# Routing iterations written out beside the last phase of the main loop, and the gathered attention's weights split beside the search for the largest scores

## The chip, the cores and the metric

The kernel runs on one core of one Trainium2 chip. The metric is the device time of one execution in microseconds (us), the median over the runs; lower is better. The engines are named as in the profile: PE (TensorE), DVE (VectorE), ACT (ScalarE), POOL (GpSimd), SP (SyncE, which issues the DMAs here).

## What is computed

The reference is one transformer block on 32 sequences of 512 tokens, 256 wide. First comes full attention (16 heads of 16, LoRA weights), a residual and a layer norm, giving `x`. Then a feed-forward part with two branches: a light one (attention in windows of 64 tokens, 8 heads of 64) and a heavy one (full attention between 128 chosen query tokens and 256 chosen key tokens). NQ is 128, NKV 256, of 512 tokens. The tokens are chosen by a router, and this is the part that matters here:

```python
def route(x, routing_token, num_tokens):
    s = jnp.einsum('bnd,rd->brn', x, routing_token).reshape(x.shape[0], x.shape[1])
    logk = jnp.log(min(num_tokens * FETCH, float(n)))
    def body(ab, _):
        a, bb = ab
        a = EPS * (logk - jax.nn.logsumexp((s + bb) / EPS, axis=-1, keepdims=True))
        bb = -jax.nn.relu(s + a)
        return ((a, bb), None)
    (a, bb), _ = jax.lax.scan(body, (zeros, -s), None, length=50)
    scores = jnp.exp((s + a + bb) / EPS)
    sel_scores, sel_idx = jax.lax.top_k(scores, num_tokens)
light = local_attn(_ln(x, ln_w, ln_b), Wqkv, Wout_l)
sq, iq = route(x, rt_q, NQ)
skv, ikv = route(x, rt_kv, NKV)      # 256 of 512
heavy = heavy_attn(x[br, iq], x[br, ikv], skv, ...) * sq[..., None]
```

The output is the layer norm of `x + light + out`, where `out` holds `heavy` at the chosen tokens and a constant vector elsewhere.

## The kernel before, in words

The program is one straight list of instructions per engine, with semaphores between the engines. Five pieces follow each other.

**Weights of the first part** (lines 201 to 337) are loaded and prepared.

**The main loop** (`run`, line 339) is written out in 34 phases, p = -2 to 33. Phase p does the scores of sequence p's first attention ("cur"), and, for sequence p - 1, everything up to the light branch ("prev"): the output projection, the layer norm, the two routing dot products `s` (line 731, written to `route_d` in HBM at line 424), the windowed attention; the last projection of the light branch (`lz`, line 865) falls into the next phase ("tail"). A phase has 64 steps, numbered 4m + k. What PE, ACT and DVE each do in a step is fixed by `tiles_of` (line 60); each engine goes through the same steps in its own queue, in order. PE fills one of three rotating PSUM banks per tile, and waits until the tile three places back has been taken. In steps 26 to 57 the windowed attention goes through four pairs of heads, eight steps to a pair: scores `S` (PE line 824, maxima on DVE line 654, exponentials on ACT line 542), the normalising on POOL (lines 510 and 513), transposes `T` (PE line 846, copied out by DVE line 695 and ACT line 594) and the product `O` (PE line 857, copied out by ACT line 596). Phase p = 32 has no "cur" work left: it holds only "prev" of the last sequence. Phase 33 holds only its `lz` tiles and the write of `light_d`. An all-engine barrier ends the loop.

**The routing** (block at line 928) reads the dot products of all 32 sequences and both routers back as one tile of 64 rows by 512 (`s_r`, line 932). DVE and ACT then pass a turn to and fro: DVE makes `low = min(s, na)` and `nm` (lines 970 and 971), ACT makes the exponential with its sum and the logarithm (lines 944 and 946), DVE makes the new `na` (line 973). The first iteration of the reference is put into the start value of `na`, and the other 49 are a hardware loop on both engines (`Fori`, lines 942 and 969). Then DVE finds the 128th and 256th largest value with 32 pairs of `max` and `match_replace` (lines 989 and 991), ranks the chosen tokens, and PE transposes the ranks.

**The heavy weights** (block at line 1065): seven DMAs on SP, copies to the high part on ACT (line 1081), the low part as a difference on DVE (lines 1092 and 1095).

**The heavy stage** (`run_heavy`, line 1107) goes through the sequences again and is not touched.

Of the kernel before, what the change touches and what calls it, by code (L numbers as in the profile page):

```python
# [6 lines left out]
F32 = mybir.dt.float32  # L7
BF16 = mybir.dt.bfloat16
F32R = mybir.dt.float32r
HI, LO = 0, 1  # L10
# [4 lines left out]
P = 128  # L15
NB = 32
# [80 lines left out]


# [27 lines left out]
def block_kernel(nc, x, xT, wq, wk, wv, wo, aq, ak, av, ao, bq_, bk_, bv_, bo_,  # L126
# [3 lines left out]
    with ctx:  # L130
# [123 lines left out]

        with ExitStack() as c1:
            def sb1(name, shape, dt=F32):
                return c1.enter_context(nc.sbuf_tensor(name, shape, dt))
            xT_s = [sb1(f"xT_s{n}", [P, C, S]) for n in range(2)]
# [80 lines left out]
            def run(phases):  # L339
# [30 lines left out]
                with nc.Block() as block:  # L370
                    @block.sync
                    def _(sp):
                        for f, (p, par, has) in enumerate(phases):
# [48 lines left out]
                            if "prev" in has:  # L422
                                sp.wait_ge(*taken(f, "rt"))
                                sp.dma_start(seq(route_d, p - 1).rearrange("a r s -> (a r) s"), rsT).then_inc(s_route_out, 16)
                            if "prev" in has:
                                sp.wait_ge(s_xn, 2 * T * (prevs + 1))
                                sp.dma_start(seq(norm_d, p - 1).rearrange("a p e -> (a p) e"),
                                             rms[:, :, :].rearrange("p t e -> p (t e)")).then_inc(s_norm_out, 16)
# [87 lines left out]
                    def _(act):  # L516
                        for f, (p, par, has) in enumerate(phases):
# [28 lines left out]

                            for m in range(16):
                                for k in range(4):
# [56 lines left out]
                                    if "prev" in has and (m, k) in ((4, 2), (4, 3), (5, 0), (5, 1)):  # L605
# [6 lines left out]
                                                             scale=sc[:, 7, t:t + 1]).then_inc(s_xn, 1)  # L612
                            if "cur" in has:
                                heads_out(3)

                    @block.vector
                    def _(dve):
# [7 lines left out]
                        for f, (p, par, has) in enumerate(phases):  # L625
# [10 lines left out]

                            for m in range(16):
                                for k in range(4):
# [88 lines left out]
                                    if "prev" in has and 11 <= 4 * m + k < 11 + 2 * T:  # L727
# [5 lines left out]
                                            op0=ALU.mult, op1=ALU.add, accum_out=rs[:, r, t:t + 1]).then_inc(s_rt, 1)  # L733

                    @block.tensor
                    def _(pe):
# [171 lines left out]
                      ("xT", -2, NB - 4))  # L908
# [4 lines left out]
        r_in = sem("r_in"); r_init = sem("r_init"); r_t = sem("r_t"); r_e = sem("r_e"); r_l = sem("r_l"); r_a = sem("r_a")  # L913
        r_dve = sem("r_dve"); r_score = sem("r_score"); r_T = sem("r_T"); r_end = sem("r_end"); r_slot = sem("r_slot")
        r_top = sem("r_top"); r_key = sem("r_key")
        R = 2 * NB
        with ExitStack() as c2:
            def sb2(name, shape, dt=F32):
                return c2.enter_context(nc.sbuf_tensor(name, shape, dt))
            s_r = sb2("s_r", [R, S]); low = sb2("low", [R, S]); e_r = sb2("e_r", [R, S])  # L920
            one = sb2("one", [R, S]); key = sb2("key", [R, S]); work = sb2("work", [R, 2, S])
            gt = sb2("gt", [R, S]); eq = sb2("eq", [R, S]); cum = sb2("cum", [R, S]); mask = sb2("mask", [R, S])
            slot = sb2("slot", [R, S]); score = sb2("score", [R, S]); inv = sb2("inv", [R, S])
            top = sb2("top", [R, 2, 8])
            logk = sb2("logk", [R, 1]); room = sb2("room", [R, 1]); kk = sb2("kk", [R, 1]); thr = sb2("thr", [R, 1])
            smax = sb2("smax", [R, 1]); na = sb2("na", [R, 1]); nm = sb2("nm", [R, 1]); se = sb2("se", [R, 1])
            ln = sb2("ln", [R, 1]); cnt = sb2("cnt", [R, 1])
            with nc.Block() as block:
                @block.sync
                def _(sp):  # L930
                    for r in range(2):
                        sp.dma_start(s_r[r * NB:(r + 1) * NB, :],
                                     route_d[:, r * T:(r + 1) * T, :].rearrange("b t s -> b (t s)")).then_inc(r_in, 16)
                    sp.wait_ge(r_slot, 1)
                    sp.dma_start(slot_d, slot[:, :]).then_inc(r_end, 16)
                    sp.wait_ge(r_end, 16)

                @block.scalar
                def _(act):

                    nc.scalar.preload_act_table_set("natural_log_exp_and_others")
                    with act.Fori(0, ITERS - 1) as i:
                        act.wait_ge(r_t, i * 2 + 2)
                        nc.scalar.activation(e_r[:, :], low[:, :], ACT.Exp, bias=nm[:, 0:1], accum_out=se[:, 0:1]).then_inc(r_e, 1)
                        act.wait_ge(r_e, i + 1)
                        nc.scalar.activation(ln[:, :], se[:, :], ACT.Ln).then_inc(r_l, 1)
                    act.wait_ge(r_key, 1)
                    nc.scalar.activation(score[:, :], low[:, :], ACT.Exp).then_inc(r_score, 1)

                @block.vector  # L950
                def _(dve):
                    n_dve = [0]

                    def link(ins):
                        n_dve[0] += 1
                        ins.then_inc(r_dve, 1)
                        dve.wait_ge(r_dve, n_dve[0])

                    for r, k in ((0, NQ), (NB, NKV)):
                        nc.vector.memset(logk[r:r + NB, :], math.log(min(k * 9.0 / 8.0, S))).then_inc(r_init, 1)  # L960
                        nc.vector.memset(kk[r:r + NB, :], float(k)).then_inc(r_init, 1)

# [518 lines left out]
```

## Time and profile before

| | us |
|---|---|
| median of 3 runs | 4965.06 (4962.95 to 4969.4) |
| the profiled execution | 4952.39 |
| its span in the trace | 4950.7 |
| mean granted TensorE clock, as a share of 2.4 GHz | 0.961 |
| PE busy / DVE busy / ACT busy / POOL busy | 4320.9 / 3104.4 / 2535.9 / 1281.8 |

Starts in the trace count from the start of the span. A row of the timeline gives start, length, engine, line, operation and tiles, how often, and in brackets the idle time of that engine just before, with what ended it. Lengths of two instructions on one engine overlap a little, so the distance of two starts is the better measure of what one costs. Of TensorE's clock the profile gives the granted share: 1.00 is 2.4 GHz and 0.50 is 1.2 GHz.

### The profile page before, as it was taken

How to read it: one execution, taken by the hardware profiler on the slowest of the kernel's cores; microseconds unless marked ns; L12 is line 12 of the kernel's file. 1: busy time of each engine (PE TensorE's matmuls, PEld its weight loads, DVE VectorE, ACT ScalarE, POOL GpSimd, SP SyncE). 2: the span in 40 equal slices, each digit the busy share in tenths (PEclk: the TensorE clock that was granted, in tenths of full speed). 3: DMA queues.
4: the chain of work that ended last, by engine and by line, in shares of the span. 5: the costliest groups of instructions: out<-in, count | busy, mean ns of one | idle time of the engine just before them, and what ended most of it. 6: DMA issues, size and time to landing. Idle time of an engine off the chain costs nothing. (4 is left out here: it accounts for less than half of the span.)

```text
span 4950.7 us, 77232 instructions
## 1 busy us (share of the span) xinstructions
PE 4320.9 (87%) x27192; PEld 2662.4 (54%) x27192; DVE 3104.4 (63%) x6178; ACT 2535.9 (51%) x5404; POOL 1281.8 (26%) x1361
## 2 busy tenths in 40 slices
PE   3799999999999999999999999999998308999998
PEld 1355555555555555555555555555555207888887
DVE  3666666666666666666666666666663365666666
ACT  0455555555555555555555555555555413444443
POOL 1122222222222222222222222222221103444343
PEclk8899999999999999999999999999999759999998
DMA  3222211222111221122211222211200001222121
GB/s 108 74 69 72 65 61 61 65 67 68 62 61 61 66 70 61 61 71 72 65 61 61 64 69 66 64 61 61 63 23 18 6 21 60 75 75 75 61 75 60
DMA packets 192660, 307.37 MB, mean 62 GB/s; under 512 B 40416, under 2 KB 80288, under 8 KB 192288
## 3 DMA queue, kind: packets, MB, share of 16 engines
q1 hardware_dynamic: 192288, 302.48, 19.4%
q8 instruction: 225, 3.69, 0.3%
q14 instruction: 147, 1.20, 0.1%
HBM read 182.52 MB, written 117.70 MB: 61 GB/s over the span
## 5 line engine op out<-in xcount | busy, mean ns | idle before, releaser
L643 DVE TENSOR_REDUCE nmax<-PS 128x2 f32<-128x1024 f32 x1024 | 1252.1, 1223 | 703.1 <-PE PS L895 702.6
L554 ACT ACTIVATE probs<-PS 128x1024 f32<-128x1024 f32 x1024 | 1048.6, 1024 | 563.1 <-PE PS L882 559.8
L510 POOL TENSOR_TENSOR pl_own<-pl_own,recl 128x768 f32<-128x768 f32 x192 | 281.8, 1468 | 1164.1 <-DVE recl L705 1164.1
L882 PE MATMUL PS<-qs,ks 50*128 50x512 f32 x2048 | 516.5, 501 | 28.5 <-ACT probs L554 25.3
L749 PE MATMUL PS<-probs,vx 128*17 128x512 f32 x4096 | 540.3, 599 | 0.0
L895 PE MATMUL PS<-ks,qs 48*128 48x512 f32 x2048 | 441.4, 426 | 66.5 <-DVE nmax L643 47.7
L542 ACT ACTIVATE pl_own<-PS,nml 128x256 f32<-128x256 f32 (+1 forms) x768 | 337.9, 451 | 118.2 <-DVE nml L654 69.4
L882 PEld LDWEIGHTS PS<-qs,ks 50*128 50x128 f32 x2048 | 192.1, 184 | 361.5 <-issue 253.7
L857 PEld LDWEIGHTS PS<-qk,vl 128*64 128x64 f32 x2560 | 186.9, 136 | 192.7 <-ACT qk L594 170.5
L857 PE MATMUL PS<-qk,vl 128*64 128x256 f32 (+3 forms) x2560 | 223.0, 319 | 74.5 <-ACT qk L594 74.1
L196 PE MATMUL PS<-xlT,wl 128*128 128x512 f32 x512 | 226.3, 442 | 68.5 <-DVE xlT L711 68.5
L1236 ACT ACTIVATE ph<-PS,nmh 128x257 f32<-128x257 f32 x256 | 118.5, 476 | 313.1 <-DVE nmh L1267 313.1
L846 PE MATMUL PS<-ident,pl_own 128*128 128x128 f32 x1344 | 230.7, 288 | 46.6 <-ACT xn L542 31.1
L895 PEld LDWEIGHTS PS<-ks,qs 48*128 48x128 f32 x2048 | 198.7, 190 | 129.7 <-DVE nmax L643 88.9
L846 PEld LDWEIGHTS PS<-ident,pl_own 128*128 128x128 f32 x1344 | 139.9, 140 | 212.7 <-ACT xn L542 111.7
L485 POOL TENSOR_TENSOR xn<-xn,b_o 128x1024 f32<-128x1024 f32 x32 | 75.7, 2365 | 627.3 <-DMA xn<-in_x_dram 627.3
L865 PE MATMUL PS<-wlo,qkl 128*128 128x256 f32 x1024 | 234.6, 382 | 0.8 <-ACT qkl L596 0.8
L510 POOL TENSOR_TENSOR xn<-xn,recl 128x768 f32<-128x768 f32 x64 | 93.9, 1467 | 521.7 <-DVE recl L705 521.7
L586 ACT ACTIVATE qkl<-PS 128x512 f32<-128x512 f32 x128 | 76.6, 599 | 268.0 <-PE PS L198 267.9
L824 PE MATMUL PS<-qkl 64*128 64x256 f32 x1536 | 208.8, 376 | 0.0
L865 PEld LDWEIGHTS PS<-wlo,qkl 128*128 128x128 f32 x1024 | 189.5, 190 | 34.7 <-DVE x L698 10.7
L198 PE MATMUL PS<-xlT,wl 128*128 128x512 f32 x512 | 207.3, 405 | 0.0
(231 smaller groups left out, 8958.4 us busy)
## 6 DMA issues: line engine op xcount, KB each, us to landing
parts_d<-parts SPq DMA_DIRECT2D x256, 256.0 KB, 2.0
qs<-parts_d SPq DMA_DIRECT2D x768, 64.0 KB, 2.2
ks<-parts_d SPq DMA_DIRECT2D x768, 64.0 KB, 2.2
xT_s<-in_xT_dram SPq DMA_DIRECT2D x32, 512.0 KB, 3.7
xn<-in_x_dram SPq DMA_DIRECT2D x32, 512.0 KB, 3.8
norm_d<-xn SPq DMA_DIRECT2D x32, 512.0 KB, 2.6
light_d<-x SPq DMA_DIRECT2D x32, 512.0 KB, 3.1
norm<-norm_d SPq DMA_DIRECT2D x32, 512.0 KB, 4.8
```

Of the source, the lines that this page charges most:

```text
L196: nc.tensor.matmul(out_, a(LO), b(HI), start=start, stop=False)
L510: nc.gpsimd.tensor_tensor(wide, wide, recl[:, h, 0:3].rearrange("p (j a) -> p j a", a=1) .broadcast_to([P, 3, 2 * P]), ALU.mult).then_inc( ...
L542: ins = nc.scalar.activation(to[:, 2 * P * j:2 * P * j + wide], b[:, 2 * P * (j % 2):2 * P * (j % 2) + wide], ACT.Exp, bias=nml[:, h, j:j ...
L554: nc.scalar.activation(probs[:, 2 * (n % 3):2 * (n % 3) + 2, :], PS[:, 2:4, :], ACT.Exp).then_inc(s_p, 1)
L643: nc.vector.reduce_max(top[:, u // 2 % 4, u % 2, :], PS[:, 0:2, :], AX.X, negate=True).then_inc(s_max, 1)
L749: ins = nc.tensor.matmul(PS[32 * r:32 * r + W1, PV_BANK, :], vx[par][:, t, 4 * hg + r, :], probs[:, 2 * ((32 * curs + 2 * m + r // 2) % 3) ...
L824: ins = nc.tensor.matmul(into[r][:, at_], q[r][:, j * P - WIN:j * P + WIN], k[r][:, (j - 1) * P:(j + 1) * P], start=False, stop=True, skip ...
L846: ins = nc.tensor.transpose(b[:, at_ * P:(at_ + 1) * P], piece, ident[:, :])
L857: ins = nc.tensor.matmul(b[D2 * r:D2 * r + D2, first:last], vl[:, kb, D2 * (2 * n + r):D2 * (2 * n + r + 1)], pTl[:, from_:from_ + last - ...
L865: ins = nc.tensor.matmul(b[:, E * (t % 2):E * (t % 2) + E], alT[:, m, t * P:(t + 1) * P], wlo[:, m, :], start=m == 0, stop=m == M2 - 1)
L882: ins = nc.tensor.matmul(PS[:, 2 + a, :], ks[par][rows, slot, t * P:(t + 1) * P], qs[par][rows, slot, :], start=True, stop=True)
L895: ins = nc.tensor.matmul(PS[:, a, :], qs[1 - par][rows, slot, t * P:(t + 1) * P], ks[1 - par][rows, slot, :], start=True, stop=True)
```

## The change

1. The routing turns leave their own block. A new piece "route" is in phase p = 32 alone. `turns(step)` deals 50 turns to the steps 24 to 63: one in each step, and two in each fourth (27, 31, ... 63). They stand behind the tiles of their step, in the queues of DVE and of ACT, written out, without a hardware loop. Turn 0 takes the maximum first; each later one begins with `na`. There are 50 turns where the loop had 49, so the recurrence runs once more.
2. The read-back of the dot products is issued by SP in phase 32, behind the write of the last sequence's and ahead of the write of `norm_d`. `s_r`, `low` and `e_r` are views of the two `xT_s` buffers, which now outlive the main loop. The load of the activation table goes to ACT's start of phase 32, the small memsets to DVE's.
3. The rest of the routing (the last `na`, the search, the ranks, the transposes) and the loading and splitting of the heavy weights become one block. SP issues the seven weight DMAs first and then waits for the ranks; ACT copies the high parts and then makes the scores; the low parts are made by POOL instead of DVE.

```diff
+ROUTE_FROM = 24
+def turns(step):
+    first, last = (max(0, (at_ - ROUTE_FROM) * ITERS // (64 - ROUTE_FROM)) for at_ in (step, step + 1))
+    return range(first, last)
...
+        xT_s = [sb(f"xT_s{n}", [P, C, S]) for n in range(2)]
+        s_r, low, e_r = xT_s[0][0:R, 0, :], xT_s[0][0:R, 1, :], xT_s[1][0:R, 0, :]
...
+                            if "route" in has:
+                                sp.wait_ge(s_route_out, 16 * (prevs + 1))
+                                for r in range(2):
+                                    sp.dma_start(s_r[r * NB:(r + 1) * NB, :],
+                                                 route_d[:, r * T:(r + 1) * T, :].rearrange("b t s -> b (t s)")).then_inc(r_in, 16)
...
+                            def balance(i):
+                                act.wait_ge(r_t, 2 * i + 2)
+                                nc.scalar.activation(e_r, low, ACT.Exp, bias=nm[:, 0:1], accum_out=se[:, 0:1]).then_inc(r_e, 1)
+                                act.wait_ge(r_e, i + 1)
+                                nc.scalar.activation(ln[:, :], se[:, :], ACT.Ln).then_inc(r_l, 1)
+                            if "route" in has:
+                                nc.scalar.preload_act_table_set("natural_log_exp_and_others")
...
+                            def balance(i):
+                                if i == 0:
+                                    dve.wait_ge(r_init, 6)
+                                    dve.wait_ge(r_in, 32)
+                                    link(nc.vector.reduce_max(smax[:, :], s_r, AX.X))
+                                else:
+                                    dve.wait_ge(r_l, i)
+                                    nc.vector.tensor_scalar(na[:, :], ln[:, :], nm[:, 0:1], logk[:, 0:1], ALU.subtract,
+                                                            ALU.subtract).then_inc(r_a, 1)
+                                    dve.wait_ge(r_a, i)
+                                nc.vector.tensor_scalar(low, s_r, na[:, 0:1], None, ALU.min).then_inc(r_t, 1)
+                                nc.vector.tensor_scalar(nm[:, :], smax[:, :], na[:, 0:1], -1.0, ALU.min, ALU.mult).then_inc(r_t, 1)
...
+                                    if "route" in has:
+                                        for i in turns(4 * m + k):
+                                            balance(i)
...
-                      ("xT", -2, NB - 4))
+                      ("xT", -2, NB - 4), ("route", NB, NB))
...
-                    with act.Fori(0, ITERS - 1) as i:
...
-                    with dve.Fori(0, ITERS - 1) as i:
...
-                    for n, (src, dst) in enumerate(zip(w_in, (whk, whv, who))):
-                        dve.wait_ge(h_whi, n + 1)
-                        nc.vector.tensor_tensor(dst[:, LO, :, :], src[:, :, :], dst[:, HI, :, :], ALU.subtract)
...
+                        for n, (src, dst) in enumerate(zip(w_in, (whk, whv, who))):
+                            pool.wait_ge(h_whi, n + 1)
+                            nc.gpsimd.tensor_tensor(dst[:, LO, :, :], src[:, :, :], dst[:, HI, :, :], ALU.subtract)
```

The order of PE's instructions is the same in both programs. The first place is DVE in phase 32, the pair of heads of steps 42 to 49; before, its rows were these (654, 651 and 652 are maxima of `S`, 695 copies of `T`, 705 the reciprocals):

```order
L654 TENSOR_REDUCE nml<-PS 128x2 x2
L695 COPY qk<-PS 128x512
L651 TENSOR_REDUCE nml<-PS 128x1
L652 TENSOR_REDUCE nml<-PS 128x1
L651 TENSOR_REDUCE nml<-PS 128x1
L652 TENSOR_REDUCE nml<-PS 128x1
L695 COPY qk<-PS 128x512
L705 RECIPROCAL recl<-suml 128x8
```

Now the first half of such a pair reads so (678 is `na`, 681 `low`, 682 `nm`; 706 is the old 654 and 747 the old 695):

```order
L706 TENSOR_REDUCE nml<-PS 128x2 x2
L678 TENSOR_SCALAR na<-ln,nm,logk 64x1
L681 TENSOR_SCALAR xT_s<-xT_s,na 64x512
L682 TENSOR_SCALAR nm<-smax,na 64x1
L747 COPY qk<-PS 128x512
L678 TENSOR_SCALAR na<-ln,nm,logk 64x1
L681 TENSOR_SCALAR xT_s<-xT_s,na 64x512
L682 TENSOR_SCALAR nm<-smax,na 64x1
L678 TENSOR_SCALAR na<-ln,nm,logk 64x1
L681 TENSOR_SCALAR xT_s<-xT_s,na 64x512
L682 TENSOR_SCALAR nm<-smax,na 64x1
```

Every tile that DVE takes now has a turn in front of it that waits for ACT, and every turn has tiles in front of it that wait for PE.

The second place is ACT, at the end of one pair and the start of the next (624 copies `T`, 571 and 573 are the turn's exponential and logarithm, 626 copies `O`, 563 are the exponentials of `S`), as it is now:

```order
L624 ACTIVATE qk<-PS 128x384
L571 ACTIVATE xT_s,se<-xT_s,nm 64x512
L573 ACTIVATE ln<-se 64x1
L626 ACTIVATE qkl<-PS 128x512
L571 ACTIVATE xT_s,se<-xT_s,nm 64x512
L573 ACTIVATE ln<-se 64x1
L563 ACTIVATE pl_own,suml<-PS,nml 128x256 x2
L571 ACTIVATE xT_s,se<-xT_s,nm 64x512
L573 ACTIVATE ln<-se 64x1
```

Before, the two copies and the exponentials stood next to each other; now one turn lies between the last `T` and `O`, and one between `O` and the next `S`.

The third place is POOL in the joined block, which gets these rows behind its old ones:

```order
L1101 MEMSET null_col 128x4
L1106 TENSOR_TENSOR whk<-w_in_k,whk 128x1024
L1106 TENSOR_TENSOR whv<-w_in_v,whv 128x1024
L1106 TENSOR_TENSOR who<-w_in_o,who 128x1024
L1109 TENSOR_TENSOR kh<-null_col,kh 128x4x2 x2
```

They were on DVE before, at lines 1087, 1092 and 1095, behind the whole search.

## Rows read from the trace of the kernel before

**Rows 1.** The page: granted TensorE clock in 40 slices of 124 us.

```profile
PEclk8899999999999999999999999999999759999998
```

**Rows 2.** Windows by stage: length, busy us and instructions per engine, clock, DMA.

```profile
3785.00:3837.00 52.00, 37.67 (x185) 28.65 (x185) 16.40 (x48) 14.55 (x26) 7.67 (x11) 0.84 0.08 31
3837.00:3881.00 44.00, 30.93 (x254) 20.72 (x252) 17.32 (x39) 21.47 (x78) 14.44 (x16) 1.00 0.00 1
3881.00:3893.00 12.00, 7.14 (x32) 6.00 (x32) 1.48 (x5) 0.16 (x1) 0.00 (x0) 1.00 0.11 44
3893.00:4012.00 119.00, 0.00 (x0) 0.00 (x0) 43.65 (x153) 50.95 (x148) 0.00 (x0) 0.50 0.01 1
4012.00:4073.00 61.00, 1.12 (x8) 0.93 (x8) 56.56 (x117) 0.63 (x1) 0.00 (x0) 0.50 0.01 2
```

**Rows 3.** Timeline of DVE: the loop's last turn and its exit.

```profile
4009.42 0.27 DVE L973 TENSOR_SCALAR na<-ln,nm,logk 64x1 f32<-64x1 f32 x1 [1.12 <-ACT ln L946]
4010.07 0.48 DVE L970 TENSOR_SCALAR low<-s_r,na 64x512 f32<-64x512 f32 x1 [0.39 <-DVE na L973]
4011.79 0.27 DVE L973 TENSOR_SCALAR na<-ln,nm,logk 64x1 f32<-64x1 f32 x1 [1.12 <-ACT ln L946]
4012.26 0.48 DVE L977 TENSOR_SCALAR low<-s_r,na 64x512 f32<-64x512 f32 x1 [0.21 <-DVE na L973]
```

**Rows 4.** Waits of engines in the window of the loop: total us, times, longest.

```profile
ACT e_r L944 <- DVE nm L971: 66.3, 49, 2.7
DVE na L973 <- ACT ln L946: 54.8, 49, 1.1
```

**Rows 5.** Timeline of DVE: start and end of the stretch that the turns move into.

```profile
3836.70 0.69 DVE L688 TENSOR_SCALAR qkl<-PS 128x512 f32<-128x512 f32 x1 [0.67 <-PE PS L198]
...
3888.28 0.69 DVE L698 TENSOR_TENSOR x<-PS,x 128x512 f32<-128x512 f32 x1 [2.76 <-PE PS L865]
3892.90 0.06 DVE L960 MEMSET logk<- 32x1 f32 x1 [3.92 <-PEq L905]
...
3895.33 0.68 DVE L967 TENSOR_REDUCE smax<-s_r 64x1 f32<-64x512 f32 x1 [1.50 <-DMA s_r<-route_d]
```

**Rows 6.** Timeline of SP: the two writes of phase 32.

```profile
3830.15 0.29 SPq L424 DMA_DIRECT2D route_d<-oT  x1
3833.64 0.32 SPq L427 DMA_DIRECT2D norm_d<-xn  x1
```

**Rows 7.** Timeline of PE and ACT: one O, the next S, and the last O's copy.

```profile
3863.68 1.74 PE L857 MATMUL PS<-qk,vl 128*64 128x192 f32 x20 [0.73 <-ACT qk L594]
3865.59 1.03 PE L824 MATMUL PS<-qkl 64*128 64x256 f32 x8
...
3880.36 0.60 ACT L596 ACTIVATE qkl<-PS 128x512 f32<-128x512 f32 x1 [1.92 <-PE PS L857]
```

**Rows 8.** Windows of the main loop's start, columns as in rows 2.

```profile
100.00:150.00 50.00, 20.49 (x55) 7.62 (x55) 29.69 (x30) 1.35 (x2) 0.00 (x0) 0.51 0.24 64
```

**Rows 9.** One line's instructions: lengths in ns, least/median/most.

```profile
L711 DVE TENSOR_TENSOR xlT<-oT,xlT x64: 681/1049/1629, 249.4 to 3821.9; 128x512 fp32r<-128x512 f32 x64
L1347 DVE TENSOR_SCALAR outb<-sums,mv,sc x128: 405/490/559, 4156.1 to 4946.2; 128x256 f32<-128x256 f32 x128
L510 POOL TENSOR_TENSOR pl_own<-pl_own,recl x192: 1466/1467/1470, 285.5 to 3875.0; 128x768 f32<-128x768 f32 x192
L1196 POOL TENSOR_TENSOR nsplit<-norm,nsplit x32: 2341/2362/2371, 4092.6 to 4865.7; 128x1024 fp32r<-128x1024 f32 x32
```

**Rows 10.** Timeline of DVE: from the last copy of the routing to the heavy stage.

```profile
4072.41 0.41 DVE L1012 COPY scoreT<-PS 128x256 f32<-128x256 f32 x1
4073.39 0.06 DVE L1087 MEMSET null_col<- 128x4 f32 x1 [0.57 <-PEq L928]
4084.23 1.22 DVE L1092 TENSOR_TENSOR whk<-w_in_k,whk 128x1024 fp32r<-128x1024 f32 x1 [10.78 <-ACT whk L1081]
...
4088.18 0.24 DVE L1313 COPY cols<-slotT 128x4 f32<-128x4 f32 x2 [0.30 <-PEq L1065]
```

More of the change, by code:

```diff
@@ L247, in _ @@
                     dve.wait_ge(s_ready, 1)
+        R = 2 * NB
+        xT_s = [sb(f"xT_s{n}", [P, C, S]) for n in range(2)]
+        s_r, low, e_r = xT_s[0][0:R, 0, :], xT_s[0][0:R, 1, :], xT_s[1][0:R, 0, :]
+        logk = sb("logk", [R, 1]); kk = sb("kk", [R, 1]); na = sb("na", [R, 1]); nm = sb("nm", [R, 1])
+        smax = sb("smax", [R, 1]); se = sb("se", [R, 1]); ln = sb("ln", [R, 1])
+        r_in = sem("r_in"); r_init = sem("r_init"); r_t = sem("r_t"); r_e = sem("r_e"); r_l = sem("r_l"); r_a = sem("r_a")
+        r_dve = sem("r_dve"); r_score = sem("r_score"); r_T = sem("r_T"); r_end = sem("r_end"); r_slot = sem("r_slot")
+        r_top = sem("r_top"); r_key = sem("r_key")
         with ExitStack() as c1:
@@ L257, in sb1 @@
                 return c1.enter_context(nc.sbuf_tensor(name, shape, dt))
-            xT_s = [sb1(f"xT_s{n}", [P, C, S]) for n in range(2)]
             qk32 = sb1("qk32", [P, 2 * C, S])
@@ L635, in parts_of_max @@
                                 return nc.vector.tensor_tensor(shift[:, 1, :], rows, shift[:, 0, :], ALU.subtract)
+                            def balance(i):
[10 more added lines that the diff above has]
+                                nc.vector.tensor_scalar(nm[:, :], smax[:, :], na[:, 0:1], -1.0, ALU.min, ALU.mult).then_inc(r_t, 1)
+                            if "route" in has:
+                                for r, k in ((0, NQ), (NB, NKV)):
+                                    nc.vector.memset(logk[r:r + NB, :], math.log(min(k * 9.0 / 8.0, S))).then_inc(r_init, 1)
+                                    nc.vector.memset(kk[r:r + NB, :], float(k)).then_inc(r_init, 1)
+                                    nc.vector.memset(na[r:r + NB, :], math.log(S) - math.log(min(k * 9.0 / 8.0, S))).then_inc(r_init, 1)
                             for m in range(16):
@@ L733, in _ @@
                                             op0=ALU.mult, op1=ALU.add, accum_out=rs[:, r, t:t + 1]).then_inc(s_rt, 1)
+                                    if "route" in has:
+                                        for i in turns(4 * m + k):
+                                            balance(i)
                     @block.tensor
@@ L907, in block_kernel @@
             pieces = (("load", -2, NB - 3), ("next", -1, NB - 2), ("cur", 0, NB - 1), ("prev", 1, NB), ("tail", 2, NB + 1),
-                      ("xT", -2, NB - 4))
+                      ("xT", -2, NB - 4), ("route", NB, NB))
             run([(p, p % 2, tuple(piece for piece, first, last in pieces if first <= p <= last)) for p in range(-2, NB + 2)])
         slotT = sb("slotT", [P, T, 2 * NB]); scoreT = sb("scoreT", [P, T, 2 * NB])
-        r_in = sem("r_in"); r_init = sem("r_init"); r_t = sem("r_t"); r_e = sem("r_e"); r_l = sem("r_l"); r_a = sem("r_a")
```

224 lines of the change are left out of this document (97 added, 127 removed).

## The prediction

> **What bounds the kernel now.** I read the clock's slices first, to find where the kernel is not bound by PE. The 40 slices show 0.9 or more nearly everywhere and a hole in slices 32 and 33 [rows 1]. The windows by stage say what lies there [rows 2]: from 3837 to 3881 the windowed attention of the last sequence, in which DVE is busy 17.3 of 44 us and ACT 21.5; then the `lz` tiles, the write and the barrier; then 119 us of routing turns in which PE does nothing, DVE is busy 43.7 and ACT 51.0; then 61 us of search, almost all of it DVE. The change touches only these stages and the 15 us behind them.
>
> In the turns no engine is the bound: they hand a value to and fro. The waits show it [rows 4]: ACT stood idle for DVE 66.3 us in all and DVE for ACT 54.8 us, 49 times each. One turn is 2.37 us, from one `na` at 4009.42 to the next at 4011.79 [rows 3]. So a second piece of work can run in the gaps, if it asks for no more than about 1.1 us of DVE and 1.0 us of ACT per turn. The attention of rows 2 asks for 17.3 and 21.5 us, against 50 turns: 0.35 and 0.43 us each. By room alone it fits.
>
> **Cost of a turn written out.** In the loop `low` starts 0.65 us after `na` starts; at the exit, with no way back to the loop's head, 0.47 us after it [rows 3]. `na` itself is 0.27 long. Without a hardware loop the distance lies between 0.30 (its length and a short hand-over) and 0.47. I take 0.30, since the exit still passes the loop's own branch. A turn is then 2.37 - 0.35 = 2.02 us; the other end, 2.19, would add 48 x 0.17 = 8 us and is kept for the range.
>
> **The path before.** I measure from the moment at which DVE is through with the tile of step 24, 3836.70 + 0.69 = 3837.39 [rows 5], to the last `low` at 4012.26 [rows 3]: 174.9 us.
>
> **The path after.** Turn 0 starts at the same moment if its data are there. SP writes the dot products at 3830.15 and is next needed at 3833.64 for `norm_d` [rows 6]. The read of `s_r` in the trace ended DVE's wait at 3895.33, 2.4 us after the block's first instruction at 3892.90 [rows 5]. With a like time for the write the data land at about 3830.15 + 2.4 + 2.5 = 3835.1, before 3837.39, so this costs nothing, and the write of `norm_d`, queued behind it, is not held either. Then:
>
> - the maximum, 0.7 us, and 48 turns of 2.02 us up to the last copy of O (two more turns stand behind it in step 63): 97.7 us.
> - D, what the tiles add to the chain of turns. Where a tile's wait fits beside the other engine's half of the turn it costs nothing. The places where it does not are those at which PE needs long between two tiles: O and then the next S. In the trace O is 1.74 us and from its start to the end of S it is 2.9 us [rows 7]. Count from the end of ACT's copy of the last T, at 0. ACT's next exponential would be due at 2.02, but the copy of O (0.6) stands ahead of it: O is full at 1.8, so it starts 0.4 late. DVE's maxima of S begin at 3.0 and end at 4.2, where `na` was due at 3.5: 0.7 more. That is 1.1 us for each of three such places, and about 2.5 us for the rest (the last projections, the second scores): D = 5.8 at 2.4 GHz. At 1.2 GHz O takes 3.5 and S is full at 6.0; the two delays become 2.1 and 2.0, and D = 3 x 4.1 + 2.5 = 14.8.
> - Which clock? PE's 30.9 us of work [rows 2] are spread over more than twice the time, a busy share near 0.3. At the main loop's start PE was busy 20.5 of 50 us and was granted 0.51 throughout [rows 8]. So I take D nearer the slow end, 11 us.
> - behind the copy of O: in the trace from 3880.36 + 0.60 [rows 7] to the end of `z` at 3888.97 [rows 5], 8.0 us, which hides the last two turns (4.0 us). The `lz` matmuls in it are 7.14 us at 1.00 [rows 2]; if the clock is low when they start and rises on the way I estimate 2.4 us more (the other ends are 0 and 7.1).
> - from 3888.97 to the next block's first instruction 3.9 us as before [rows 5], then the memset of `one` and the last `na`, 0.8 us. The read-back and the maximum are no longer here.
>
> Together 97.7 + 11 + 8.0 + 2.4 + 3.9 + 0.8 = 123.8 us, against 174.9: a gain of 51.1. The fiftieth turn is in the sum.
>
> **POOL beside DVE.** In the stretch POOL now normalises while `low` runs, which reads and writes 512 values in SBUF. Two rows show DVE beside POOL [rows 9]: a two-input operation is 0.68 us at least, 1.05 in the median and 1.63 at most; a one-input one (as `low` is) 0.41, 0.49 and 0.56. There are 16 POOL operations of 1.47 us; some dozen `low` fall beside one. At 0.1 us each that is 1 us, which I take; the two-input row gives up to 12 x 0.9 = 11 us, as the other end. This leaves 50 us.
> The Trainium skill (SBUF — State Buffer, "SBUF: two separate sides") says that DVE in a two-port mode and POOL hold a shared pair of ports by an exclusive lock for the whole instruction, the other being blocked. The longest L711 in rows 9 agrees with it, the one-input row hardly does; by the rule each `low` waits for what is left of a 1.47 us operation, and the sum would be about 8 us higher.
>
> **The weights.** From the block boundary at 4073.39 to the heavy stage's first DVE row at 4088.18 there are 14.8 us in which only DMAs, ACT and DVE's splits run [rows 10]. Joined with the search, this goes: the loads took until 4083 (about 10 us from their first issue), ACT needs about 4 us, and POOL's three differences are 2.36 us each by a row of the same size and kind [rows 9]. All of it ends some 20 us into a search of 57 us [rows 2]. The search's operations are waited for by nobody but themselves; SP has no other work there; the ranks' write stands behind the seven DMAs in SP's queue but comes 40 us after them. What could be lost is 7 us, if POOL's three operations held the search for their full length; I take 0, as `max` and `match_replace` have one input. Gain 14.8 us.
>
> The moved table load is on ACT at the start of phase 32, where ACT has nothing to do before its first copy; the six memsets lie beside a wait of DVE.
>
> **Sum.** 50 + 14.8 = 65 us. The profiled execution took 4952.39 us and would take 4887.4. It is 12.7 us below the median of 4965.06; the forecast for the median is 4965 - 65 = **4900 us**, 1.3% less. A measurement of this kernel can tell about 0.2% (10 us) from no change.
>
> **Rivals.**
> - *The clock stays high.* For it: through 3837 to 3881 the grant was 1.00 with PE at 70% [rows 2]. Against: rows 8. Then D is 5.8 and `lz` costs nothing more: 7.6 us better, with no POOL cost 8.6, so 4891 us. Chance 0.17.
> - *POOL holds `low`* for its whole operation. For it: the longest of L711. Against: L1347. About 8 us more, 4908 us; this is what the Trainium skill's rule would make of it. Chance 0.12.
> - *The weights do not get out of the way*, so that the second part does not do what it says: ACT or POOL finish late, or the block's start is pushed by the seven issues. Against: 40 us of room. 4915 us. Chance 0.05.
> - *The hand-over convoy*, slower than before. Both queues are in order, so one tile that PE has not filled stops the turn, the stopped turn stops the next take, and this stops PE, three banks on. If nothing overlaps, the 50 turns (102 us) and the attention with `lz` (51.6 us) add up, with 4.7 us behind them: 158 us. With PE at 1.2 GHz its 38 us of work [rows 2] double: 196 us, and with POOL's 16 long operations and their 16 short ones (30 us) in line as well 226 us, against 174.9. Less 14.8 for the weights this is 36 us slower, 5001 us. It decides from the point where a turn takes more than (174.9 + 14.8 - 8.0 - 2.4 - 3.9 - 0.8 - 0.7) / 48 = 3.6 us on average. Against it: the tiles need well under half of the gaps. Chance 0.02; with half of its price the change would be within 0.2%, 0.03.
>
> **How the numbers follow.** The forecast has 0.61, the rivals 0.17, 0.12, 0.05, 0.02 and 0.03. The range reaches down to the high clock and a few us for the runs' own spread, 4887, and up to a slow clock throughout (D 14.8, `lz` 7.1: 8.5 us) with half of the dearer turn (4) and the POOL end by the rule (7): 4920. Faster by over 0.2%: 0.95; within 0.2%: 0.03; slower: 0.02.
>
> **What would show it.** The turns' `low` to `low` distance at 2.0 where no tile stands between (if 2.2, the turn is mis-sized). From the `low` of turn 0 to that of turn 48 about 108 us. The granted clock of that stretch between 0.5 and 0.8, and the late starts of `na` and of the exponential behind S and O alone. `low` at 0.48 to 0.6 us beside POOL. The first row of the heavy stage about 1 us behind the last copy of the ranks, and POOL's last difference some 20 us into the search. The prediction is wrong if the turns average over 2.5 us, if the clock is at 1.00 in the stretch, or if the search is longer than 57 us.

## The result, and the profile after

The changed kernel took 4894.6 us in the median of 4 runs (4882.3 to 4904.07), the kernel before 4964.85 us (4962.95 to 4969.4, 4 runs). The ratio is 0.9852 with a 95% interval of 0.9827 to 0.9876: 70 us, or 1.5%, faster. The profiled execution of the changed kernel took 4882.3 us, with a span of 4880.6.

The windows by stage of the changed kernel (length; busy us of PE, PEld, DVE, ACT, POOL; granted clock; DMA share, GB/s), which answer to [rows 2]:

```profile
3785.00:3832.00 47.00, 32.94 (x172) 25.56 (x166) 15.35 (x53) 13.87 (x25) 6.80 (x9) 0.85 0.11 37
3833.00:3941.00 108.00, 46.19 (x248) 29.80 (x246) 61.61 (x183) 68.25 (x222) 16.10 (x16) 0.64 0.00 1
3941.00:3951.30 10.30, 9.03 (x32) 7.37 (x32) 2.98 (x8) 2.34 (x7) 0.00 (x0) 0.79 0.00 0
3951.30:3956.10 4.80, 0.00 (x0) 0.00 (x0) 0.76 (x3) 0.00 (x0) 0.59 (x5) 0.94 0.27 109
3956.10:4017.20 61.10, 1.11 (x8) 0.93 (x8) 56.55 (x117) 3.67 (x6) 7.29 (x5) 0.50 0.15 43
```

The 44 us of attention and the 119 us of turns are now one stage of 108 us, in which no engine is busy for more than two thirds. PE's share of it is 0.43, and the granted clock fell from 1.00 to 0.64 of 2.4 GHz. The `lz` tiles behind it take 9.03 us of PE instead of 7.14.

The timeline of DVE at both ends of that stage and at the end of the joined block (start, length, engine, line, operation, tiles, idle before and its releaser) answers to [rows 3, 5, 10]:

```profile
3832.51 0.67 DVE L675 TENSOR_REDUCE smax<-xT_s 64x1 f32<-64x512 f32 x1
3833.21 0.48 DVE L681 TENSOR_SCALAR xT_s<-xT_s,na 64x512 f32<-64x512 f32 x1
...
3950.52 0.69 DVE L750 TENSOR_TENSOR x<-PS,x 128x512 f32<-128x512 f32 x1 [2.76 <-PE PS L920]
3955.27 0.48 DVE L1051 MEMSET one<- 64x512 f32 x1 [4.06 <-PEq L960]
3955.79 0.27 DVE L1054 TENSOR_SCALAR na<-ln,nm,logk 64x1 f32<-64x1 f32 x1
3956.09 0.48 DVE L1056 TENSOR_SCALAR xT_s<-xT_s,na 64x512 f32<-64x512 f32 x1
...
4016.24 0.41 DVE L1091 COPY scoreT<-PS 128x256 f32<-128x256 f32 x1
4017.19 0.24 DVE L1326 COPY cols<-slotT 128x4 f32<-128x4 f32 x2 [0.54 <-PEq L1017]
```

The maximum starts without any wait for data. From the end of step 24's tile (3832.59) to the last `low` it is now 123.5 us, against 174.9: 51.4 us less. From the last `low` to the heavy stage's first DVE row it is 61.1 us instead of 75.9: 14.8 less. The two spans differ by 70.1: of the rest, 4.8 us were gained ahead of step 24, where both programs have the same instructions but for the read-back's issue, the table load and six short memsets, and 0.9 was lost in the heavy stage. This part is taken to be spread and not the change: in the 14 traces of this study step 24 ends between 3832.4 and 3855.8, and the changed kernel's four executions have spans of 4880.6, 4886.8, 4899.0 and 4902.4 at mean clocks of 0.965, 0.963, 0.959 and 0.958. What follows is therefore read by stage.

One place of the changed kernel's timeline shows what the prediction had mis-seen. DVE first, from the reciprocals of step 48 to the next pair's maxima:

```profile
3899.80 0.20 DVE L757 RECIPROCAL recl<-suml 128x8 f32<-128x8 f32 x1 [1.91 <-ACT pl_own L563]
3899.92 0.22 DVE L678 TENSOR_SCALAR na<-ln,nm,logk 64x1 f32<-64x1 f32 x1
3900.18 1.66 DVE L681 TENSOR_SCALAR xT_s<-xT_s,na 64x512 f32<-64x512 f32 x1
3901.76 0.20 DVE L682 TENSOR_SCALAR nm<-smax,na 64x1 f32<-64x1 f32 x1
3903.07 0.26 DVE L678 TENSOR_SCALAR na<-ln,nm,logk 64x1 f32<-64x1 f32 x1 [1.12 <-ACT ln L573]
3903.37 0.48 DVE L681 TENSOR_SCALAR xT_s<-xT_s,na 64x512 f32<-64x512 f32 x1
...
3905.16 1.29 DVE L706 TENSOR_REDUCE nml<-PS 128x2 f32<-128x512 f32 x2 [1.19 <-PE PS L879]
3906.37 0.26 DVE L678 TENSOR_SCALAR na<-ln,nm,logk 64x1 f32<-64x1 f32 x1
```

POOL beside it:

```profile
3900.09 1.47 POOL L531 TENSOR_TENSOR pl_own<-pl_own,recl 128x768 f32<-128x768 f32 x1 [19.39 <-DVE recl L757]
```

And PE at the same place, O and the next scores (answers to [rows 7]):

```profile
3900.29 3.25 PE L912 MATMUL PS<-qk,vl 128*64 128x192 f32 x20 [5.63 <-ACT qk L624]
3903.47 0.61 PE L874 MATMUL PS<-far,halves 64*128 64x512 bf16 x2
3903.88 1.25 PE L879 MATMUL PS<-qkl 64*128 64x256 f32 x8
```

Three things stand there. The reciprocals come ahead of the step's turn in DVE's queue and wait for ACT's exponentials of S, so this `na` starts 0.9 us late. The `low` behind it takes 1.66 us instead of 0.48: it started 0.09 us after POOL's multiplication, which the same reciprocals had released, and ended 0.28 us after it. And O takes 3.25 us instead of 1.74: PE had been idle for 5.63 us, and the clock granted from 3900.30 to 3903.50 is 0.50, which is 1.2 GHz. DVE then waits 1.19 us for S.

The lengths of all 50 of the turns' `low` (least, median, most in ns), against [rows 9]:

```profile
L681 DVE TENSOR_SCALAR xT_s<-xT_s,na x50: 477/478/1658, 3833.2 to 3943.2; 64x512 f32<-64x512 f32 x50
```

Exactly four, one behind each of the four reciprocals, are at 1.66 us, the other 46 at 0.48. The Trainium skill (SBUF — State Buffer, "SBUF: two separate sides") has this, for a DVE operation in a two-port mode, as an exclusive lock for the whole instruction, held by whichever of the two starts first. The four rows agree with it: each of these `low` starts behind POOL's operation and ends 0.28 us behind its end.

The distance of one turn's `low` from the next is 2.02 us wherever no other work makes the turn wait. What single turns have beyond this ("excess") was taken from the starts of the 50 `low` in each trace. In the changed kernel it is 11.0 us over the 48 turns up to the last O: 4 x 0.87 at the reciprocals, 4 x 1.18 at the held `low`, 1.17 + 1.27 behind O at the next S and 0.13 behind the third O at the copy of T, 0.25 elsewhere.

### The profile page after: what moved, and what is told of

The parts are those of the page before. It is cut to its first block and busy times, and to the rows that moved or that the text cites. A ratio compares the mean times of both kernels' runs of the same rounds, so it can differ in the third digit from the quotient of the medians.

```text
span 4880.6 us, 76833 instructions
## 1 busy us (share of the span) xinstructions
PE 4339.8 (89%) x27192; PEld 2672.7 (55%) x27192; DVE 3103.3 (64%) x6175; ACT 2532.9 (52%) x5407; POOL 1289.9 (26%) x1367
## 5 line engine op out<-in xcount | busy, mean ns | idle before, releaser
L920 PEld LDWEIGHTS PS<-wlo,qkl 128*128 128x128 f32 x1024 | 190.9, 191 | 35.6 <-DVE x L750 10.8
```

The costliest lines, as they stand in the source:

```text
L920: ins = nc.tensor.matmul(b[:, E * (t % 2):E * (t % 2) + E], alT[:, m, t * P:(t + 1) * P], wlo[:, m, :], start=m == 0, stop=m == M2 - 1)
```

## The experiments

The experiments were timed in three groups, each beside the kernel before: its median was 4957 us for the first four, 4960 (one run) for *join_unrolled*, *both_free*, *warm* and *warm_free*, and 4962 for the last four. "Stretch" is from the end of step 24's tile to the last `low`: 174.9 before, 123.5 in the changed kernel.

**The two halves of the change apart.** *join_only* has only the joined block, with the old hardware loop in it; *turns_only* has only the turns in phase 32, with the weights in their own block and split by DVE as before.

```diff
-                      ("xT", -2, NB - 4), ("route", NB, NB))
+                      ("xT", -2, NB - 4))
...
+                        with dve.Fori(0, ITERS - 1) as i:
```

> The second part alone: the routing keeps its hardware loop of 49 turns in a block of its own place, but the weights are loaded and split (low parts on POOL) in that block. If the two parts are independent: 4965 - 14.8 = 4950 us, from the last low to the heavy stage's first row 61.1 us as in the changed kernel (75.9 before), a turn 2.37 us. Rival (the joined block gains only because the turns have left it, or the seven loads hold the read-back of s_r): less than 10 us gained, over 4955.

> The first part alone: turns in phase 32, weights in a block of their own behind the search, low parts on DVE. If the parts are independent: the changed kernel's time plus 14.8 us, about 4909 us, with the stretch from the tile of step 24 to the last low at 123.5 us as in the changed kernel (174.9 before). Rival (the parts share something): not within 5 us of 4909.

*turns_only* took 4909.57 us (ratio 0.9894, 0.9878 to 0.9911), its stretch is 123.6 us and the part behind the last `low` 75.9, as before: that half is as expected. *join_only* took 4945.71 us (0.9979, 0.9962 to 0.9995), 11.5 us less than the kernel before in its group and not 14.8; by stage its joined block gave 75.9 - 65.1 = 10.8 us. DVE's timeline shows where the 4 us are, at the head of the search:

```profile
4019.82 0.68 DVE L1078 SCALAR_TENSOR_TENSOR key<-xT_s 64x512 f32<-64x512 f32 x1
4020.53 2.46 DVE L1080 TENSOR_SCALAR work<-key 64x512 f32<-64x512 f32 x1
4023.02 2.44 DVE L1081 COPY key<-work 64x512 f32<-64x512 f32 x1
4025.50 0.69 DVE L1087 MAX8 top<-work 64x8 f32<-64x512 f32 x1
4026.22 0.08 DVE L1089 MATCH_VALUE_LOAD work<-top,work 64x8 f32 x1
4026.30 0.67 DVE L1089 MATCH_REPLACE8 work<-top,work 64x512 f32<-64x512 f32 x1
```

with POOL's three differences beside them:

```profile
4019.93 2.78 POOL L1125 TENSOR_TENSOR whk<-w_in_k,whk 128x1024 fp32r<-128x1024 f32 x1 [119.66 <-ACT whk L1045]
4022.68 2.51 POOL L1125 TENSOR_TENSOR whv<-w_in_v,whv 128x1024 fp32r<-128x1024 f32 x1
4025.15 2.52 POOL L1125 TENSOR_TENSOR who<-w_in_o,who 128x1024 fp32r<-128x1024 f32 x1
```

In this kernel the split waits for ACT, which has 49 turns in front of the copies, and so begins with the search. The two short one-input operations take 2.46 and 2.44 us instead of 0.42 each, one behind each of POOL's first two; `max` and `match_replace` keep their 0.69 and 0.67 beside the third. In the changed kernel the same three differences lie further on, beside the pairs alone:

```profile
3957.89 0.42 DVE L1062 COPY key<-work 64x512 f32<-64x512 f32 x1
...
3965.85 0.69 DVE L1068 MAX8 top<-work 64x8 f32<-64x512 f32 x1
3966.57 0.08 DVE L1070 MATCH_VALUE_LOAD work<-top,work 64x8 f32 x1
3966.65 0.67 DVE L1070 MATCH_REPLACE8 work<-top,work 64x512 f32<-64x512 f32 x1
```

```profile
3966.64 2.36 POOL L1106 TENSOR_TENSOR whk<-w_in_k,whk 128x1024 fp32r<-128x1024 f32 x1 [10.94 <-ACT whk L1036]
```

There they cost nothing. The weights' 14.8 us thus came whole because the loads, issued at the block's start, took 10 us, and that kept POOL off the search's first two operations. What was held and what was not differs in pace: the held operations do 512 values in 0.42 to 0.48 us when alone, `max` and `match_replace` need 0.69 and 0.67 for as many.

**The hardware loop by itself.** *join_unrolled* is *join_only* with the 49 turns written out:

```diff
-                        with dve.Fori(0, ITERS - 1) as i:
+                        for i in range(ITERS - 1):
```

> The joined block alone (nothing moved into phase 32), as in the run join_only, but with the 49 turns written out instead of a hardware loop. Theory: a turn is 2.02 us as in the changed kernel instead of 2.37, so that the turns take 49 x 0.35 = 17 us less: low 0 to low 48 about 97 instead of 114. Rival (the 0.35 us come from what surrounds the turns in phase 32, or from the address of the tiles): 114.

It took 4927.17 us in its one run. The distance from the first `low` to that of turn 48 is 96.96 us (114.05 in *join_only*), 2.02 a turn at every place:

```profile
3940.75 0.26 DVE L1072 TENSOR_SCALAR na<-ln,nm,logk 64x1 f32<-64x1 f32 x1 [1.12 <-ACT ln L1041]
3941.05 0.48 DVE L1069 TENSOR_SCALAR xT_s<-xT_s,na 64x512 f32<-64x512 f32 x1
3941.45 0.20 DVE L1070 TENSOR_SCALAR nm<-smax,na 64x1 f32<-64x1 f32 x1
3942.77 0.27 DVE L1072 TENSOR_SCALAR na<-ln,nm,logk 64x1 f32<-64x1 f32 x1 [1.12 <-ACT ln L1041]
```

So 17 of the 51 us are the loop's, and would have come without moving anything; the overlap with the attention gave the other 34.

**The stalls in the turns taken away.** *no_norm* leaves out the last sequence's normalising, so POOL holds nothing, and the wait at the reciprocals stays. *recip_after_turn* puts the turn of the steps 32, 40, 48 and 56 ahead of the reciprocals in DVE's queue:

```diff
+                                    early = "route" in has and 4 * m + k in (32, 40, 48, 56)
+                                    if early:
+                                        for i in turns(4 * m + k):
+                                            balance(i)
                                     if "prev" in has and 4 * m + k in (32, 40, 48, 56):
```

> The changed kernel with POOL's normalising of the windowed attention cut to one column in phase 32 alone (the last sequence's weights are left unnormalised; 32 operations of 1.47 and 0.4 us become 32 of about 0.2 us). If POOL holds low: all 50 low take 0.48 us (four took 1.66), and the stretch from low of turn 0 to low of turn 48 is 107.95 - 4 x 1.18 = 103.2 us. Rival (the four long low wait for something that the reciprocal or na does on DVE itself): still 1.66 four times, the stretch within 1 us of 107.95.

> The changed kernel with DVE's order turned round in steps 32, 40, 48 and 56: the turn first, then the reciprocal that waits for ACT's exponentials and releases POOL. Theory (D is mostly this place: 0.92 us of waiting in the reciprocal and 1.18 us of low held by POOL, four times): low of turn 0 to low of turn 48 falls from 107.95 by 4 x 2.1 = 8.4 us, or by 3.7 at least if POOL now holds the next low instead; 99.5 to 104.3 us. The prediction's account (D is mostly O and the next S, 12 of 15 us): within 2 us of 107.95.

*no_norm* took 4881.82 us (0.9846, 0.9825 to 0.9868), *recip_after_turn* 4888.43 us (0.9853, 0.9837 to 0.987). In *no_norm* all 50 `low` are 477 to 480 ns, so it is POOL that holds them. In *recip_after_turn* the wait at the reciprocals is gone and, since POOL now starts behind the turn's `low`, so is nearly all of the hold: the longest `low` is 675 ns. Both edits were expected to shorten low 0 to low 48 by 3.7 us or more, and both missed: it is 107.6 and 107.5 us against 107.95, and the stretch is 123.3 us in both, 0.2 less than in the changed kernel. The excess moved: DVE's waits for the next S (1.19 us above) are now

```profile
3882.21 1.29 DVE L710 TENSOR_REDUCE nml<-PS 128x2 f32<-128x512 f32 x2 [2.89 <-PE PS L883]
3906.03 1.29 DVE L710 TENSOR_REDUCE nml<-PS 128x2 f32<-128x512 f32 x2 [2.69 <-PE PS L883]
```

in *no_norm*, and in *recip_after_turn*

```profile
3887.94 1.29 DVE L706 TENSOR_REDUCE nml<-PS 128x2 f32<-128x512 f32 x2 [3.91 <-PE PS L883]
3911.89 1.29 DVE L706 TENSOR_REDUCE nml<-PS 128x2 f32<-128x512 f32 x2 [3.59 <-PE PS L883]
```

O starts when ACT has copied the last T, and the next S when O is done, whatever the turns did in between. The theory that came out of this: two chains run side by side from that copy, the turns with their stalls and PE with O and S mostly at 1.2 GHz, and the later one counts.

**Both chains.** *both_free* has both edits of above. *warm* keeps PE's clock up by matmuls that fill its idle time in phase 32, into a bank that nobody reads; *warm_free* has all three edits.

```diff
+                                if "route" in has and (kind == "O" or kind == "S" and not n % 2):
+                                    for _ in range(12):
+                                        nc.tensor.matmul(PS[:, PV_BANK, :], wl[:, HI, 0, 0:P], wl[:, HI, 0, 0:S], start=True, stop=True)
```

> In phase 32 the turn of the reciprocal steps stands ahead of the reciprocals, and the last sequence's probabilities are not normalised (that part is left out), so that neither the reciprocal's wait for ACT nor a hold by POOL is left in the turns. Theory (D, the 10.3 us over 48 turns of 2.02, is set by PE's O and the next S at a low clock, and the other stalls lay in its shadow): from the low of turn 0 to that of turn 48 it stays at 107 to 108 us, the excess now in three waits of DVE for S of 3 to 4 us each. Rival (the stalls add up one by one): 107.9 - 8.2 = 99.8 us.

> The changed kernel with twelve matmuls of 512 columns (0.23 us each at 2.4 GHz) put ahead of each O and each scores tile of phase 32, into an unused bank, where PE stood idle for 4 to 6 us. Theory (PE idles ahead of O, so the clock is at 1.2 GHz when O starts, 3.25 us instead of 1.74): the granted clock of the stretch goes from 0.63 to over 0.9, O takes 1.74 us, the lz tiles 7.1 instead of 9.0 us. The reciprocals' waits and the POOL holds stay (8.2 us), and the 2.4 us of excess at O and S go: low 0 to low 48 about 105.5, end of the last write of z 8.0 instead of 9.9 us behind the copy of O, together about 4.3 us less. Rival (the clock does not matter for the turns): 107.9, and only the 1.9 us of lz. Rival (the added matmuls are in the way of tiles): more than 108.

> Both edits together (the last sequence is not normalised; that part is left out). Theory (two chains of about equal length run side by side, so both have to go): low 0 to low 48 is 97 plus three times up to 1.1 us for O and S, 99 to 101 us, and with lz at the high clock the stretch from the end of step 24's tile to the last low goes from 123.5 to about 114. Rival (the turn order, not PE's speed, sets the wait for S): low 0 to low 48 stays at 106 to 108.

These three were run once each (4880.11, 4886.68 and 4884.87 us) and are read from their traces. *both_free* is between the two expectations: 105.7 us from low 0 to low 48 and an excess of 8.8 us, 8.3 of it at the waits behind O (3.09, 3.15, 2.09). *warm* missed: 111.7 us, the rival in which the matmuls are in the way. Where a scores tile follows an O at once, PE is not idle ahead of it, and the twelve matmuls put 2.9 us between them. *warm_free* missed for the same reason (106.8 us, excess 4.54 and 4.30 at S). So the matmuls were left out there:

```diff
-                                if "route" in has and (kind == "O" or kind == "S" and not n % 2):
+                                if "route" in has and (kind == "O" or kind == "S" and n % 4 == 2):
```

> As the run warm, but without the twelve matmuls ahead of those scores tiles that follow an O at once, where they cost 3.0 us of PE's path; they stay ahead of O and of each pair's second scores, where PE is idle. Theory: the two long waits of the run warm lose 3.0 us and vanish or nearly do (4.2 to about 1.2, 2.3 to 0), the reciprocals' waits and the POOL holds stay at 8.2 us: low 0 to low 48 105.5 to 106.5 us against 107.9 in the changed kernel, lz in between 7.1 and 9.0: 1 to 4 us less than the changed kernel in all. Rival (the matmuls ahead of O are in the way too): 108 or more.

> The same, with the turns ahead of the reciprocals and the last sequence not normalised (that part is left out). Theory (PE's O and next S at 1.2 GHz, and the reciprocal's wait with POOL's hold, are two chains side by side, each of which hides most of the other): excess over 48 turns of 2.02 us is 11.0 in the changed kernel, 10.7 with one chain's cause gone, 8.8 with both causes of the turns' chain gone, and now 3 to 5 us, so low 0 to low 48 100 to 102 us. Rival (something else keeps S late, as the order of the copies of T on ACT): 105 or more.

*warm_early* took 4884.61 us (0.9842, 0.9821 to 0.9863). Its low 0 to low 48 is 106.7 us, `lz` takes 7.14 us at 1.00, and the stretch is 120.3: 3.2 less than in the changed kernel, within the 1 to 4 us expected. *warm_early_free* (one run, 4900.85 us, of which 3855.8 lie ahead of the end of step 24) gives 103.5 us and an excess of 6.5: below all others, but not the 3 to 5 expected. PE's rows of it say why:

```profile
3898.45 3.26 PE L923 MATMUL PS<-qk,vl 128*64 128x192 f32 x20 [3.53 <-ACT qk L628]
3901.64 0.61 PE L885 MATMUL PS<-far,halves 64*128 64x512 bf16 x2
3902.04 1.85 PE L890 MATMUL PS<-qkl 64*128 64x256 f32 x8
...
3922.57 1.74 PE L923 MATMUL PS<-qk,vl 128*64 128x192 f32 x20 [1.03 <-ACT qk L628]
3924.25 0.39 PE L885 MATMUL PS<-far,halves 64*128 64x512 bf16 x2
3924.47 1.03 PE L890 MATMUL PS<-qkl 64*128 64x256 f32 x8
```

The matmuls failed to keep the first O warm (it is still at 1.2 GHz, behind 3.53 us of idleness), but not the second. With no other stall in the turns, this one kernel shows the price at both clocks: DVE waited 4.05 us for S behind the first and 1.23 behind the second, and the excess is 4.13 at 1.2 GHz, and 1.31 and, behind the third O, 0.50 at 2.4 GHz. The excess of the six kernels side by side, in us:

| kernel | at the reciprocals and just behind | behind O | elsewhere | sum |
|---|---|---|---|---|
| changed kernel | 8.2 | 2.6 | 0.2 | 11.0 |
| *no_norm* | 3.5 | 7.0 | 0.2 | 10.7 |
| *recip_after_turn* | 0.7 | 9.8 | 0.2 | 10.6 |
| *both_free* | 0.5 | 8.3 | 0 | 8.8 |
| *warm_early* | 8.2 | 1.3 | 0.2 | 9.7 |
| *warm_early_free* | 0.6 | 5.9 | 0 | 6.5 |

Sorted by place instead of by kind, the same traces show which chain counts. There are four pairs of heads, and so four places with a reciprocal. At the first no O stands in front of the next S; at the second and third O and the next S follow, at the fourth O and the copy of a T. In brackets stands the time from the start of O to DVE's first maximum of S, where that maximum waited for PE.

| kernel | first | second | third | fourth |
|---|---|---|---|---|
| changed kernel | 2.05 | 3.21 (4.50) | 3.31 (4.87) | 2.18 |
| *no_norm* | 0.86 | 3.82 (5.11) | 3.61 (5.20) | 2.15 |
| *recip_after_turn* | 0.39 | 4.06 (5.37) | 3.74 (5.33) | 2.15 |
| *both_free* | 0.21 | 3.17 (4.46) | 3.24 (4.80) | 2.17 |
| *warm_early* | 2.06 | 3.32 (4.59) | 2.07 (no wait) | 2.07 |
| *warm_early_free* | 0.34 | 4.22 (5.48) | 1.40 (2.96) | 0.59 |

At the first place the stalls cost what they show: the maxima there wait for nothing,

```profile
3854.15 0.20 DVE L757 RECIPROCAL recl<-suml 128x8 f32<-128x8 f32 x1 [1.91 <-ACT pl_own L563]
3854.52 1.66 DVE L681 TENSOR_SCALAR xT_s<-xT_s,na 64x512 f32<-64x512 f32 x1
...
3858.24 1.27 DVE L706 TENSOR_REDUCE nml<-PS 128x2 f32<-128x512 f32 x2
```

and the excess falls from 2.05 to 0.21 when the stalls go. At the second and third, DVE waits for PE in all four kernels without added matmuls, so PE's O and S end last there, with the stalls or without them, and the excess is larger where PE takes longer. At the fourth it stays at 2.2 in these four. Where the added matmuls keep O at 1.74 us (*warm_early*, third and fourth), the turns' own stalls of 2.05 are left, and with these gone too it is 1.40 and 0.59. That is what two chains do of which the later one counts.

The rows of S show why *no_norm* and *recip_after_turn* gained so little. The 1.2 and 1.7 us won at the first place were mostly lost again at the next two, where S takes 1.49 to 1.75 us instead of 1.03 and 1.25: the clock rises later in it. At the third place the grant behind O is 0.60 in *recip_after_turn* (3909.80 to 3911.90) and 0.74 in the changed kernel (3903.50 to 3905.10). These are the rows of S there, *recip_after_turn* first, *both_free* below:

```profile
3910.15 1.70 PE L883 MATMUL PS<-qkl 64*128 64x256 f32 x8
```

```profile
3901.59 1.18 PE L887 MATMUL PS<-qkl 64*128 64x256 f32 x8
```

So the 2.2 us that *both_free* gained lie at the first place (1.8) and ahead of it (0.2). What sets the moment at which the clock rises in S was not tested.

**Fewer turns beside the attention.** *late_turns* puts one turn in each of the steps 24 to 63, and the last ten beside `lz` in phase 33; *late_warm* adds *warm_early*'s matmuls.

```diff
-    first, last = (max(0, (at_ - ROUTE_FROM) * ITERS // (64 - ROUTE_FROM)) for at_ in (step, step + 1))
-    return range(first, last)
+    if tail:
+        return {0: range(40, 42), 1: range(42, 44), 2: range(44, ITERS)}.get(step, ())
+    return range(step - ROUTE_FROM, step - ROUTE_FROM + 1) if step >= ROUTE_FROM else ()
```

> One turn in each of the steps 24 to 63 of phase 32 (40), and the other ten in the steps 0 to 2 of phase 33, beside lz and z. Theory (the turns are the chain that sets the stretch; in the changed kernel 9.9 us from the copy of O to the end of z hold only two of them): the stretch is 0.7 + 49 turns of 2.02 + D of 11 + about 5 behind the last turn = 116 us instead of 123.5, so 7 us less than the changed kernel. Rival (with fewer turns beside it, the attention itself sets the time, and D grows by what the turns shrink): 122 or more.

> late_turns and warm_early together. Theory: the excess of O and S that the longer turns hid comes out when there are fewer turns, so the matmuls are worth as much or more here: stretch 112 to 115 us, some 10 us less than the changed kernel, 0.2% of the whole. Rival: as late_turns.

*late_turns* took 4879.62 us (4876.58 to 4891.31; 0.984, 0.9817 to 0.9864) with a stretch of 116.1 us, *late_warm* 4883.87 us (4876.75 to 4893.54; 0.9847, 0.9823 to 0.9872) with 114.1. By the stretch they are 7.4 and 9.4 us shorter than the changed kernel, as expected; by the whole time their intervals overlap the changed kernel's, since the spread ahead of step 24 is larger than this. No version here was shown to be faster than the changed kernel as a whole.

## Why the prediction came out, point by point

- **The turn.** 2.02 us was predicted against 2.37 in the loop. It is 2.02 in every kernel with the turns written out. *join_unrolled* showed that it is the loop that costs 0.35 and not what surrounds it.
- **The sum of the path.** 124.8 us was predicted (123.8 and 1 for POOL); it is 123.5. Its parts: to the last O's copy 108.7 against 109.7; from there to the end of `z` 9.9 against 10.4 (`lz` cost 1.9 us more, predicted 2.4); the end 4.9 against 4.7.
- **D, 11 us.** The total is 11.0, and that is in part luck, for what it is made of was seen wrongly. The prediction had 8.5 us of it at O and S and 2.5 for the last projections and second scores; the changed kernel's trace has 2.6 at the former, 0.25 at the latter, and 8.2 at the reciprocals, a place that the prediction did not have. Its price for O and S was sound: at the second to fourth place the excess is 8.7 in the changed kernel, 8.6 in *both_free*, where nothing hides it, and one place costs 4.1 with O and most of S at 1.2 GHz (*warm_early_free*), as predicted. The step that failed is the list of what delays the turns. It left out the reciprocals' wait for ACT (0.87 us, four times) with the `low` held behind it (1.18, four times), and had 2.5 us for tiles that cost 0.25. At three places the stalls lie beside O and S and add nothing; at the first they cost 2.05, which happens to stand in for the 2.5.
- **The clock.** Predicted 0.5 to 0.8 in the stretch, by [rows 8]; it is 0.64, and each O is at 1.2 GHz behind 5.6 to 7.9 us of idle PE. The rival in which it stays high is refuted.
- **POOL beside DVE.** "`low` at 0.48 to 0.6 us beside POOL" failed: four are at 1.66. The rival with a hold had the mechanism, and a price for which the sum does not stand: 8 us were reckoned for a dozen `low`, four are hit, 4.7 us in all, of which 1.2 at the first place were really paid. That the 1 us taken was near this is luck: it was reckoned as 0.1 us for each of a dozen. The row that was read as evidence against a hold, L1347, did run beside POOL: its groups of four, 1.75 us each, lie beside POOL's operations at line 1186 of about 1 us, and were not held. But it does 256 values in 0.41 us where `low` does 512 in 0.48, and POOL's operation there has one input and not two; which of the two differences matters was not separated.
- **The weights.** 14.8 us predicted, 14.8 measured, and the first heavy row 0.5 us behind the copy. POOL's last difference ended 18 us into the block (20 predicted). The reason given (`max` and `match_replace` have one input) is not enough: *join_only* shows two one-input operations held for 2 us each. That the cost was 0 hung on when POOL starts, too.
- **The convoy** (3.6 us per turn and more) did not come: the mean turn was 2.25 us.
- **The whole.** 65 us predicted, 70 measured in the medians. The change's stages give 66.2 in the two traces; the rest lies ahead of step 24 and in the heavy stage, within the spread.

## What to carry to other kernels

When two streams are written into each other's gaps, don't add up their stalls: ask from which common event each chain starts and which arrives last. A stall that the trace shows plainly may cost nothing: here each held `low` lost 1.2 us, which counted at one place and at none of the three where PE's O came later anyway. Its removal there is worth something only together with the other chain's. Look place by place, too: a total that hardly moves can hide a gain at one place and a loss at the next. Try first what the old form costs by itself: a third of the stretch's gain was the hardware loop. And a chain of short turns beside sparse PE work pays for the slower clock exactly where PE starts again behind a long gap.

## What the runs showed of the hardware

- A hardware loop over two engines that wait for each other cost 0.35 us per iteration (2.37 against 2.02 us, 49 times).
- Beside POOL's two-input operations, a `tensor_scalar` or copy of 512 values in SBUF (0.42 to 0.48 us alone) took 1.66 us beside one of 1.47, and 2.46 and 2.44 beside ones of 2.5 to 2.8; `max` and `match_replace` of the same size (0.69 and 0.67) were not lengthened.
- Filling PE's gaps with matmuls raised the granted clock of the stretch from 0.64 to 0.81 (*warm_early*), but not everywhere: in *warm_early_free* one O behind 12 of them and 3.5 us of waiting was still at 1.2 GHz.
- All but identical instructions ahead of step 24 took between 3832.4 and 3855.8 us in 14 traces, more than most edits here were worth.
